# Graph attention with a routed expert network: a new slot table for the attention stage, and the residual add moved to GpSimd

## What was changed

The table of slots is laid out anew, so that what one engine consumes was made by another three or four slots earlier instead of two. Projections run in every second slot, half a round later for the second quad of tiles, and the first quad's normalise and transpose move from round G - 1 to G - 2. The residual add, one VectorE pass before (elu - 1 + x), becomes two GpSimd passes: x - 1 ahead of time (`less_one`), then elu + (x - 1). The scatter of a half becomes two scatters of a quad each, on a ring of five row buffers instead of two buffers of a half. The ring of weights goes from four buffers to three. The converts of the adjacency pieces ahead of the loop go from eight to four, and the first x half is loaded without a wait, since the buffer of `a` moved. `...` marks what is left out.

```diff
-QRING = 4
+QRING = 3
 PRING = 5
+XRING = 5
-        xrow = sb("xrow", [P, 2, HT, ROW], F32)
+        xrow = sb("xrow", [P, XRING, QUAD, ROW], F32)
-        w = sb("w_cols", [P, KF, PW], F32)
+        w = q[:, QRING - 1, 0:KF * PW].rearrange("p (k f) -> p k f", k=KF)
-        arow = U[:, 0, 0:2 * FEAT].rearrange("p (s f) -> p s f", s=2)
+        arow = xTr[:, 1, 0:2 * FEAT].rearrange("p (s f) -> p s f", s=2)
-        EARLY = 8
+        EARLY = 4
...
 # SyncE
+            sp.dma_start(xT0[:, :, :], A["xT_half"][0]).then_inc(xT0_in, 16)
             load_residual(0)
             sp.dma_start(xT1, A["xT_half"][1]).then_inc(xT1_in, 16)
             load_residual(1)
-            sp.wait_ge(wa_ready, 4)
-            sp.dma_start(xT0[:, :, :], A["xT_half"][0]).then_inc(xT0_in, 16)
...
 # GpSimd
+            def less_one(g, h):
+                mine = xres[:, g % 2, h * QUAD:(h + 1) * QUAD, :]
+                pool.wait_ge(xr_in[g % 2][h], (g // 2 + 1) * 16)
+                if g < 2:
+                    pool.wait_ge(g_scaled, 4)
+                pool.tensor_scalar(mine, mine, -1.0, None, ALU.add).then_inc(lessened, 1)
+
+            def residual(g, h):
+                n = g * 2 + h
+                mine = xres[:, g % 2, h * QUAD:(h + 1) * QUAD, :]
+                pool.wait_ge(elu_ready, n + 1)
+                pool.wait_ge(lessened, n + 1)
+                pool.tensor_tensor(mine, e[:, :, :], mine, ALU.add).then_inc(x1_ready, 1)
+
-            def scatter(g):
+            def scatter(g, h):
                 pool.wait_ge(route, (g + 1) * ROUTES)
-                for u in range(HT):
+                n = g * 2 + h
+                for u in range(h * QUAD, (h + 1) * QUAD):
                     for k in range(TOPK):
                         pool.indirect_dma_start(
                             A["lists"], bass.IndirectOffsetOnAxis(ap=pos[:, g % 2, u, k:k + 1].bitcast(U32), axis=0),
-                            xrow[:, g % 2, u, :], None, bounds_check=LIST_ROWS - 1).then_inc(scattered[g % 2], 16)
+                            xrow[:, n % XRING, u % QUAD, :], None, bounds_check=LIST_ROWS - 1
+                            ).then_inc(scattered[n % XRING], 16)
...
+                if exists(G - 2):
+                    residual(G - 2, 1)
+                if exists(G - 4):
+                    scatter(G - 4, 1)
+                if exists(G - 1):
+                    less_one(G - 1, 0)
+                    residual(G - 1, 0)
+                    less_one(G - 1, 1)
                 if exists(G - 3):
-                    scatter(G - 3)
+                    scatter(G - 3, 0)
+            scatter(HALVES - 1, 1)
...
 # TensorE
-                    if s in (0, 8) and exists(G - 2):
-                        router_hidden(G - 2, s // 8)
-                    if s % 8 in (1, 2, 3, 4) and exists(G - 1):
-                        project(G - 1, s // 8 * QUAD + s % 8 - 1)
+                    if s % 2 == 0 and exists(G - 1):
+                        project(G - 1, s // 2)
+                    if s == 3 and exists(G - 2):
+                        turn_rows(G - 2, 0)
+                    if s == 5 and exists(G - 2):
+                        router_hidden(G - 2, 0)
...
-                    if s in (3, 11) and exists(G - 2):
-                        router_logits(G - 2, s // 8)
...
+                    if s == 8 and exists(G - 2):
+                        router_logits(G - 2, 0)
+                    if s == 0 and exists(G - 3):
+                        router_logits(G - 3, 1)
+                    if s == 11 and exists(G - 2):
...
+                        turn_rows(G - 2, 1)
+                    if s == 13 and exists(G - 2):
+                        router_hidden(G - 2, 1)
...
 # ScalarE
+                    if s in (0, 2) and exists(G - 2):
+                        exp_parts(G - 2, 6 + s // 2)
+                    if s == 1 and exists(G - 1):
+                        take_out(G - 1)
+                    if s in (1, 2) and exists(G - 2):
+                        normalise(G - 2, 0, (0, 1) if s == 1 else (2, 3))
+                    if s % 2 == 0 and s >= 4 and exists(G - 1):
+                        exp_parts(G - 1, s // 2 - 2)
...
 # VectorE
-            def residual(g, h):
-                n = g * 2 + h
-                mine = xres[:, g % 2, h * QUAD:(h + 1) * QUAD, :]
...
-                dve.scalar_tensor_tensor(mine, e[:, :, :], -1.0, mine, ALU.add, ALU.add).then_inc(x1_ready, 1)
...
             def label(g):
-                dve.tensor_scalar(xrow[:, g % 2, :, C_TOKEN], tok0[:, :], float(g * HALF), None, ALU.add).then_inc(route, 1)
-                dve.tensor_copy(xrow[:, g % 2, :, C_FIRST], idxf[:, :, 0]).then_inc(route, 1)
+                for h in range(2):
+                    col, mine = quad_rows(g, h, C_TOKEN)
+                    dve.tensor_scalar(col, tok0[:, mine], float(g * HALF), None, ALU.add).then_inc(route, 1)
+                    col, mine = quad_rows(g, h, C_FIRST)
+                    dve.tensor_copy(col, idxf[:, mine, 0]).then_inc(route, 1)
...
+                    if s in (0, 2) and exists(G - 2):
+                        reciprocal(G - 2, 6 + s // 2)
+                    if s % 2 == 0 and s >= 4 and exists(G - 1):
+                        reciprocal(G - 1, s // 2 - 2)
...
+                    if s == 3 and exists(G - 2):
+                        elu(G - 2, 1)
+                    if s == 3 and exists(G - 3):
+                        add_bias(G - 3, 1)
...
-                    if s == 14 and even:
-                        score_copy(bn)
+                    if s == 11 and even:
+                        score_copy(bn)
...
+                    if s == 11 and exists(G - 2):
+                        add_bias(G - 2, 0)
+                    if s == 11 and exists(G - 1):
+                        elu(G - 1, 0)
...
-                    if s == 0 and exists(G - 2):
-                        residual(G - 2, 1)
-                    if s in (1, 2) and exists(G - 2):
-                        for tile in range(QUAD + (s - 1) * 2, QUAD + (s - 1) * 2 + 2):
+                    if s in (5, 6) and exists(G - 2):
+                        for tile in range(QUAD + (s - 5) * 2, QUAD + (s - 5) * 2 + 2):
                             out_stats(G - 2, tile)
```

More of the change, by code:

```diff
@@ L285, in attend_stage @@
         rank_ready = sem("rank_ready")
-        scattered = [sem(f"scattered{i}") for i in range(2)]
+        scattered = [sem(f"scattered{i}") for i in range(XRING)]
         raw_in = [sem(f"raw_in{i}") for i in range(RAWS)]
@@ L300, in attend_stage @@
         COLS = C_ROW
[L301 to L304, removed]
+        P_LOGITS, P_BEST, P_INDEX = 1, 1 + QUAD, 1 + 2 * QUAD
+        PICKS = P_INDEX
+        (R_DIF, R_DIFE, R_IDXF, R_CHOSEN, R_SEL, R_SUM, R_RSUM, R_PDIF, R_RANK, R_BASE, R_PLACE, R_POSF, R_POS) = range(1, 14)
+        R_TOK, R_ONE, R_W1, R_W2, R_DW = 17, 18, 19, 21, 23
+        ROUTES = R_DW
         ENDING = HALVES + 3
         FILL = EXPERTS * LAYERS
-        MOMENTS = {4: (0,), 5: (1,), 6: (2,), 7: (3,), 8: (4,), 9: (5, 6), 10: (7,), 11: (8, 9), 12: (10, 11),
-                   13: (12, 13), 14: (14, 15)}
+        MOMENTS = {5: (0,), 6: (1,), 7: (2, 3), 8: (4, 5), 9: (6, 7), 10: (8,), 12: (9,), 13: (10,), 14: (11, 12),
+                   15: (13, 14, 15)}
         SCALE_AT = {(1, 8): 0, (1, 12): 1, (1, 15): 2, (0, 4): 3}
@@ L380, in _ @@
             load_rows(0, 0)
-            load_rows(0, 1)
             for p in range(STAGES, STAGES + EARLY):
                 load_adj(p)
+            load_rows(0, 1)
             for G in range(ENDING):
                 b, bn = G // 2, arriving(G)
+                even, odd = bn is not None and G % 2 == 0, bn is not None and G % 2 == 1
                 for s in range(SLOTS):
@@ L390, in _ @@
                         load_adj(piece)
[L391 to L413, removed]
+                    if s == 0 and G == HALVES:
+                        sp.wait_ge(q_ready, STEPS)
+                        for n in range(RAWS):
+                            load_weight(n)
@@ new lines, in _ @@
+                    if s == 0 and G % 2 == 0 and 0 < G < HALVES:
+                        load_rows(b, 1)
+                    if s == 0 and even:
+                        for c in range(2):
+                            at_least(sp, s_ready, (bn - 1) * (BT // 2) + 7 + c)
+                            load_xT(bn, c)
+                    if s == 0 and odd:
+                        sp.wait_ge(stat_ready, bn * BT + 16)
+                        load_x(bn, 1)
+                    if s == 2 and even:
+                        sp.wait_ge(glo_ready, b * 4 + 3)
+                        load_x(bn, 0)
@@ L414, in _ @@
+                    if s == 3 and exists(G - 2):
+                        store(G - 2, 1)
+                    if s == 6 and even:
                         sp.wait_ge(glo_ready, b * 4 + 4)
                         load_x(bn, 1)
[L416 to L431, removed]
+                    if 7 <= s <= 9 and even:
```

(188 more changed lines are left out.)

164 lines of the change are left out of this document (46 added, 118 removed).

## What the kernel has to compute

```python
def gnn(x, adj, W, a):                     # x: layernorm(x)
    h = jnp.matmul(x, W)
    s1 = jnp.einsum('bnf,f->bn', h, a1)
    s2 = jnp.einsum('bnf,f->bn', h, a2)
    e = leaky_relu(s1[:, :, None] + s2[:, None, :], 0.2)
    attention = softmax(where(adj[None] > 0, e, NEG_BIG), axis=-1)
    return elu(jnp.matmul(attention, h))

x = x + gnn(layernorm(x), adj, W, a)
# router: rh = relu(f @ w1 + b1); logits = softmax(rh @ w2 + b2); top 2, softmaxed weights
# expert: three dense layers of 256 x 256; the two chosen outputs are summed by weight
x = x + ffn(layernorm(x), router..., experts...)
```

## The kernel as it stood

| | before |
|---|---|
| median of 3 runs | 1932.93 us (1930.34 to 1935.77) |
| profiled execution, its own time | 1935.57 us |
| its span in the profile | 1933.9 us |
| TensorE matmul busy, whole span | 1728.6 us (89%) |
| VectorE busy, whole span | 1499.6 us (78%) |
| ScalarE busy, whole span | 1304.4 us (67%) |
| GpSimd busy, whole span | 839.7 us (43%) |
| TensorE and VectorE busy from 100 to 1000 us | 841.0 and 754.4 us of 900 |
| scatter of 128 rows by GpSimd | 256 issues, 1.415 us each |

### Profiler output for the unedited kernel

One profiled execution on the slowest core, in us unless ns is written; L12 is line 12 of the kernel. 1 busy time (PEld: TensorE's weight loads), 2 busy tenths in 40 slices (PEclk: granted clock), 3 DMA queues, 4 the chain that ended last, 5 costly groups with the idle time before them and its releaser, 6 DMA issues. The chain is left out here.

```text
span 1933.9 us, 30799 instructions
## 1 busy us (share of the span) xinstructions
PE 1728.6 (89%) x8828; PEld 1419.5 (73%) x8829; DVE 1499.6 (78%) x3364; ACT 1304.4 (67%) x2142; POOL 839.7 (43%) x577
## 2 busy tenths in 40 slices
PE   3899998999999999999999963499999999999995
PEld 3677777776776777777777752388888888888884
DVE  4978788888789788788888854377777877787873
ACT  2458577577577676676676663278787878888784
POOL 0000042352153054054234434257667676767675
PEclk9999999999999999999999985699999999999997
DMA  7632322523434244144222252457566666666564
GB/s 265 215 128 71 120 93 83 164 96 103 130 100 146 83 132 137 64 139 143 79 97 77 88 161 88 175 91 130 98 120 104 112 115 106 119 100 122 99 101 49
DMA packets 156874, 224.56 MB, mean 116 GB/s; under 512 B 14448, under 2 KB 131824, under 8 KB 156784
## 3 DMA queue, kind: packets, MB, share of 16 engines
q1 hardware_dynamic: 103936, 151.85, 24.9%
q0 software_dynamic: 52848, 71.61, 20.7%
HBM read 131.53 MB, written 91.87 MB: 116 GB/s over the span
## 5 line engine op out<-in xcount | busy, mean ns | idle before, releaser
L543 PE MATMUL acc<-arena 128*128 128x512 f32 x3072 | 796.1, 410 | 85.9 <-DVE arena L843 85.4
L543 PEld LDWEIGHTS acc<-arena 128*128 128x128 f32 x3072 | 576.0, 192 | 251.0 <-DVE arena L843 107.1
L1356 POOL DMA_INDIRECT out<-bytes,token x280 | 460.5, 1645 | 228.9 <-DVE bytes L1521 132.1
L496 POOL DMA_INDIRECT lists<-xrow,pos x256 | 362.2, 1415 | 426.9 <-DVE logits L957 163.9
L678 ACT ACTIVATE arena<-q,faint 128x1024 fp32r<-128x1024 f32 x256 | 293.3, 1146 | 145.5 <-DVE q L836 145.2
L843 DVE SCALAR_TENSOR_TENSOR arena<-q,faint,arena 128x1024 fp32r<-128x1024 f32 x256 | 325.7, 1272 | 0.0
L836 DVE SCALAR_TENSOR_TENSOR q<-r_row,bent,bytes 128x1024 f32<-128x1024 f32 x256 | 324.9, 1269 | 0.0
L1507 DVE TENSOR_TENSOR a_lo<-relu,a_hi 128x512 fp32r<-128x512 f32 x280 | 194.0, 693 | 102.4 <-ACT a_hi L1439 92.1
L1437 ACT ACTIVATE relu<-ps_a,bias 128x512 f32<-128x512 f32 x280 | 193.1, 690 | 63.6 <-DVE bias L1474 38.8
L1439 ACT ACTIVATE a_hi<-ps_a,bias 128x512 fp32r<-128x512 f32 x280 | 191.5, 684 | 0.0
L1402 PE MATMUL ps_y<-arena,a_hi 128*128 x1120 | 185.2, 287 | 0.0
(11 more groups left out here) (172 smaller groups left out, 2461.2 us busy)
## 6 DMA issues: line engine op xcount, KB each, us to landing
bytes<-lists SPq DMA_DIRECT2D x70, 520.0 KB, 4.9
xbuf<-x SPq DMA_DIRECT2D x56, 512.0 KB, 3.9
xres<-x SPq DMA_DIRECT2D x32, 512.0 KB, 5.3
xrow<-adjT SPq DMA_DIRECT2D x32, 512.0 KB, 4.8
out<-xres SPq DMA_DIRECT2D x32, 512.0 KB, 3.0
xT_tok<-xT SPq DMA_DIRECT2D x56, 256.0 KB, 3.6
r_row<-row_terms SPq DMA_DIRECT2D x16, 512.0 KB, 4.5
bytes<-L_ffn_expert_w SPq DMA_DIRECT2D x18, 256.0 KB, 6.3
```

What stands on the lines that cost most here:

```text
L496: pool.indirect_dma_start(A["lists"], bass.IndirectOffsetOnAxis(ap=pos[:, g % 2, u, k:k + 1].bitcast(U32), axis=0), xrow[:, g % 2, u, :], ...
L543: done = pe.matmul(acc[a][:, :], gs[:, s, cols], ps[:, n % PRING, ins], start=(s == 0 and i == 0), stop=(s == SLOTS - 1 and i == 2), skip_ ...
L1356: pool.indirect_dma_start(A["out"], bass.IndirectOffsetOnAxis(ap=token[:, s, h, u:u + 1].bitcast(U32), axis=0), y[:, s, h, u, :], None, bo ...
```

## Timing with the edit

Slower: a run takes 1.4% more time than it did.

The changed kernel takes 1958.89 us (1956.59 to 1962.63) against 1931.63 us beside it, a ratio of 1.0142 with a 95% interval of 1.0114 to 1.017: slower by 27 us. The profiled execution took 1962.63 us, with a span of 1960.9 us.

A forecast was written before the change was run, and what follows sets the result against it. The prediction took TensorE to set the pace, busy 841 of 900 us, with its idle time as the most to gain. 1933 - 44 (waits) + 10 (drain) - 2 (earlier load) = 1897 us, range 1866 to 1938.

The forecast's parts named there:

- The wider slot table and a VectorE without the adds: Attention stage: wider spacing removes most VectorE stops, VectorE loses 36.4 us of adds; gain 44 us, two thirds of 66.
- Its third stop, for the score sums: VectorE's in-order queue stops for score sums made only two slots earlier, 33.3 us; wider spacing should remove most stops.
- GpSimd has room for the adds: Residual adds on GpSimd: two passes for each of 30 quads, 73 us as a floor, for which it has room.
- The strongest way to the other side: Attention stage: two-input VectorE passes stand still while GpSimd adds, VectorE needs 847 of 900 us; about 1955 us, slower 0.13.
- the guess of 2.4 us for a GpSimd pass: In the way to the other side: two GpSimd passes of 2.4 us, twice the floor, for each of 26 quads.
- The drain costs 10 us: After the last attention step: results leave some seven slots later, adds share GpSimd's queue with scatters; 10 us, an estimate.
- The prediction's row with TensorE busy for 38.5 of 50 us: Profile row taken as part of the drain after the last attention step, with TensorE busy only 38.5 of 50 us.
- The earlier load gives 2 us: Kernel's first x half: loading it earlier gives perhaps 2 us.

## Afterwards

### Why the prediction was wrong

The main cause of the measured outcome is the residual add on GpSimd. With everything else of the change kept and the add back on VectorE, the kernel took 1889.7 us; with the add on GpSimd it took 1958.9 us. The add's move costs 69 us and turns a gain of 42 us into a loss of 27.

- *The wider slot table and a VectorE without the adds give back two thirds of TensorE's waits, 44 us.* Right in size, and without the second part: with the add back on VectorE and all else of the change kept, the attention, from its first to its last matmul, took 1028.9 instead of 1075.8 us, 47 us less, and the kernel 42 us less, 0.9779 of before. TensorE's wait for the low half fell from 57.6 to 26.2 us of 900, and VectorE's waits for logits and denominators all but vanished. Its third stop, for the score sums, did not: it grew from 33.3 to 59.7 us. The slot table was not run without the new rings and the split scatter, so their shares stay open.
- *GpSimd has room for the adds, so they cost TensorE nothing.* This is the step that failed: they stood in the sum with 0 us and measured 69. GpSimd's busy time had room, 280 of 900 us being used before, but two other things didn't.
  - Half of it, 34 us, is GpSimd's queue, and 29 of the 34 its order alone. In each odd round of the loop's middle the add stands behind the all-reduce, and GpSimd idles for about 6 us ahead of that and 7.6 us behind it. In one such round ScalarE's exp then waited 13 us, VectorE 7.8 us and TensorE 4.6 us. With the all-reduce replaced by a plain copy the kernel took 1924.5 us; with only the order of the two exchanged, 1929.7 us. The attention of the kernel before has no such gap: GpSimd ran no elementwise pass beside the all-reduce there.
  - The other half, 35 us, is the difference between the run without the all-reduce (1924.5 us) and the run with the add on VectorE (1889.7 us). Most of it is blocked VectorE passes: in the run without the all-reduce, low-half passes took 1.49 instead of 1.27 us and the weight passes 1.33 instead of 1.27, about 67 us over 240 of each, against the 36 us that the adds had freed. In the changed kernel the low-half passes that overlap a GpSimd pass took 2.31 us on average, all others 1.27. That passes which read are enough for this is shown without any chain of data: with extra reading passes on GpSimd that no other engine waits for, beside VectorE's own add, the kernel took 1941.2 us, and with memsets of the same total length in their place 1894.5 us, 47 us less, with the low half at 1.28 us. How much of the 35 us is the slower chain from the elu over GpSimd's add to the next exp, for which ScalarE still waited 20 of 900 us without the all-reduce, stays open; VectorE and TensorE waited for no add there.
- *The strongest way to the other side: VectorE stands still while GpSimd adds, 1955 us.* The mechanism was named, but that the time came out near it is luck. The working had VectorE busy for 847 of 900 us and so ahead of TensorE; in the changed kernel it was busy for 764. The blocking by itself left the kernel at 1924.5 us, still faster than before, and GpSimd's queue, which the prediction did not price, made the rest. The chances of 0.09 for same (under 2%, where 1.4% falls) and 0.13 for slower were too small for a cost that no row bounded from above, and the guess of 2.4 us for a GpSimd pass was low: the two passes took some 3.4 us each. The Trainium skill's page "SBUF — State Buffer" (Who interferes with whom) says that a VectorE instruction with two inputs there contends with a GpSimd instruction that reads, not with one that only writes; the runs agree, with 1.28 us beside memsets and up to 3.4 us beside an add.
- *The drain costs 10 us.* It grew by 10.4 us, from 109.0 to 119.4 us. (The prediction's row with TensorE busy for 38.5 of 50 us still holds the last 25 us of the attention.) It stays at 116.2 us with the add on VectorE, so 7 of the 10 us belong to the rest of the change and not to the add. The later slots were named for it; no run takes them by themselves.
- *The earlier load gives 2 us.* The first attention matmul starts 6.0 us earlier. The four converts fewer ahead of the loop act there too, and no run parts the two.

The granted clock has a small part in the first half of the 69 us, as a consequence of the stops. It is the third column from the end here, from 100 to 1000 us, in the changed kernel, with the all-reduce replaced, and with the add on VectorE (it was 0.98 in the kernel before too):

```profile
100.00:1000.00 900.00, 825.08 (x3832) 660.07 (x3830) 763.64 (x1618) 567.44 (x879) 377.63 (x217) 0.96 0.34 109
```

```profile
100.00:1000.00 900.00, 839.59 (x3968) 671.80 (x3969) 805.82 (x1682) 597.59 (x922) 420.14 (x229) 0.98 0.34 113
```

```profile
100.00:1000.00 900.00, 863.58 (x4111) 699.32 (x4110) 784.92 (x1774) 616.77 (x954) 238.72 (x183) 0.98 0.35 115
```

In the odd round told of above TensorE stood idle for 4.6 us up to 542.5 us, and from 541.6 to 548.4 us its granted clock was 0.50. For the worth of it there is only an estimate, from executions of one kernel: before the change, a mean clock of 0.963 went with 1927.6 us and 0.957 with 1935.8 us, and in the changed kernel 0.955 with 1956.7 us and 0.946 with 1962.6 us. On that scale the 0.008 by which the changed kernel's mean clock lies under that of the run without the all-reduce comes to 5 to 11 of the 34 us; no run holds the clock fixed, so this is not shown. The second half has none of it: the mean clock without the all-reduce and with the add on VectorE was alike, 0.958.

### What to carry to other kernels

An engine with free time is not a free place for work: look at what stands ahead of the moved instruction in that engine's queue, and at what its reads do to the engine that is to be relieved. A pass moved from VectorE to GpSimd saved 1.2 us of VectorE and cost about twice that in stretched neighbours. When a change has several parts, price each by itself: here the add's move cost 69 us, and the rest was worth 42.

### What the runs showed of the hardware

- Between GpSimd's all-reduce and its elementwise passes there are gaps of 6.1 us and 7.6 us in which it does nothing; they move with the all-reduce when it is put behind the add and go when a plain copy takes its place. The trace of the changed kernel has 12 configuration changes ahead of the add, two in each of six rounds, and with the copy there are none:

```profile
L506 POOLq MODIFY_POOL_CONFIG  x12: 83/83/83, 240.8 to 964.5; - x12
```

  and the kernel before, whose loop had only the all-reduce and the scatters on GpSimd, has two in all ahead of its eight all-reduces:

```profile
L490 POOLq MODIFY_POOL_CONFIG  x2: 11/11/11, 3.9 to 4.0; - x2
```

  The Trainium skill's page "GPSIMD Engine Reference" (2.1 Instruction dispatch) says that the first call to a freshly loaded kernel (a routine of GpSimd's own) pays a load of about 6 us that no instruction of the profile shows. The trace agrees in size for the way into the all-reduce, with 6.1 us, and shows 7.6 us for the way back; that the gaps are such loads is not shown.
- GpSimd's add of two 128x1024 fp32 tiles took 2.33 us where VectorE stood idle, in five of 32 cases, and 3.5 us on average over the stage. The subtraction of one, with a single input of that size, took 2.81 us where VectorE stood idle, with the all-reduce put behind the add, and 3.4 us on average in the changed kernel.
- VectorE's low-half pass, with two inputs of 128x1024, took 2.31 us on average where it overlapped a GpSimd pass that reads, up to 3.43 us, and 1.28 us where it overlapped a memset.
- About a stop of TensorE of 4.6 us, up to 542.5 us, its granted clock fell to 0.50 (1.2 of 2.4 GHz) from 541.6 to 548.4 us, and four projection matmuls took 2.06 instead of 1.03 us.
